# Two-layer graph and mixture-of-experts network: the last layer's norm, top-two routing, ranks and scatter done by pairs of tiles inside the graph convolution's products

### Which function is being tuned?

```python
def _L1_gnn_ref(x, adj, W, b):
    deg = adj.sum(axis=1)
    dis = (deg + EPS) ** (-0.5)
    a_norm = dis[:, None] * adj * dis[None, :]
    h = a_norm @ x
    return h @ W.T + b

def _moe(x, Wg, W1, b1, W2, b2):
    ...
    probs = jax.nn.softmax(x_flat @ Wg, axis=-1)
    vals, idx = jax.lax.top_k(probs, K)                       # K = 2, 32 experts
    vals = vals / jnp.clip(vals.sum(-1, keepdims=True), 1e-09)
    a = idx.reshape(BTK)
    oh = jax.nn.one_hot(a, N, dtype=jnp.int32)
    rank = jnp.cumsum(oh, axis=0) - oh                        # earlier tokens of the same expert
    pos = jnp.take_along_axis(rank, a[:, None], axis=1)[:, 0]
    keep = pos < C                                            # capacity
    dest = jnp.where(keep, a * C + pos, N * C)
    token = jnp.arange(BTK) // K
    buf = jnp.zeros((N * C, D), x.dtype).at[dest].set(x_flat[token], mode='drop')
    ...                                                       # experts on buf, then gather and weigh

x = x + _L0_gnn_ref(_layernorm(x, axis=-1), adj, ...)
x = x + _L0_ffn_ref(_layernorm(x, axis=-1)[None], ...)[0]
x = x + _L1_gnn_ref(_layernorm(x, axis=-1), adj, L1_gnn_W, L1_gnn_b)
x = x + _L1_ffn_ref(_layernorm(x, axis=-1)[None], L1_ffn_Wg, ...)[0]
```

### Which lines change?

`conv_aggregate`, the following `normalise` and `route_two` become one stage, `conv_route`, with its loops unrolled. The tiles are handled in 13 pairs. While TensorE makes the products of tile t, a pair that was finished before goes through its steps: transposes of pair p inside tile 2p+2 (after block 23), its gate products inside tile 2p+3 (after block 6), its two rank products inside tile 2p+4 (after block 6). Norm, exponentials, top two, counts and slots follow on VectorE and ScalarE between their work for the products, and GpSimd scatters each pair when its slots are known. The running counts are carried from pair to pair. The zeroing of the slots (11 transfers) now starts with this stage. The new function reads the same values and does the same arithmetic for each token; only the final weights and bypass flags are still made for all tiles at the end.

```diff
--- before.py
+++ after.py
-def conv_aggregate(core, A, dis, Yhi, Ylo):
...
-def route_two(core, A, XT, XM, buf, slot_to, slot_from, weight, bypass):
...
+def conv_route(core, A, dis, Yhi, Ylo, XM, buf, slot_to, slot_from, weight, bypass):
...
+        acc = [st.ps(f"cr_acc{s}", [P, 512])[:, 0:D] for s in range(2)]
+        turn = st.ps("cr_turn", [P, KD, 2, P])
+        logits = st.ps("cr_logits", [P, 2, E2])
+        ranks = st.ps("cr_ranks", [P, 2, E2])
...
         @block.sync
         def _(sp):
...
+            for t in range(T):
+                if t > 1:
+                    sp.wait_ge(lo_done, t - 1)
+                sp.dma_start(adj[t % 2][:, :, :], A["adjT"][t, :, :].rearrange("p (t n) -> p t n", t=T)).then_inc(loaded[t % 2], 16)
+                if t == 1:
+                    sp.dma_start(w[:, :, :], A["L1_ffn_Wg"].rearrange("(k p) e -> p k e", p=P)).then_inc(w_loaded, 16)
         @block.tensor
         def _(pe):
...
+            def transposes(p):
+                pe.wait_ge(staged, p + 1)
+                if p:
+                    pe.wait_ge(copied, p)
+                for q in range(2):
+                    for k in range(KD):
+                        done = pe.transpose(turn[:, k, q, :], XM[:, 2 * p + q, k * P:(k + 1) * P], core.ident[:, :])
+                done.then_inc(turned, 1)
+            def gate(p):
+                pe.wait_ge(copied, p + 1)
+                if p:
+                    pe.wait_ge(shifted, p)
+                else:
+                    pe.wait_ge(w_loaded, 16)
+                for q in range(2):
+                    for k in range(KD):
+                        done = pe.matmul(logits[:, q, :], xt[:, k, q * P:(q + 1) * P], w[:, k, :], start=(k == 0), stop=(k == KD - 1))
+                done.then_inc(weighed, 1)
+            def rank(p):
+                pe.wait_ge(listed, p + 1)
+                if p:
+                    pe.wait_ge(positioned, p)
+                else:
+                    pe.wait_ge(built, 6)
+                pe.matmul(ranks[:, :, :], before[:, :], both[p % 2][:, :, :], start=True, stop=False)
+                pe.matmul(ranks[:, :, :], ones[:, :], sofar[p % 2][:, :, :], start=False, stop=True).then_inc(ranked, 1)
+            def product(t, tiles):
+                s = t % 2
+                for j in tiles:
+                    for a, y in ((hi, Yhi), (lo, Yhi), (hi, Ylo)):
+                        done = pe.matmul(acc[s], a[s][:, j, :], y[:, j, :],
+                                         start=(j == 0 and a is hi and y is Yhi), stop=(j == T - 1 and y is Ylo))
+                return done
+            FIRST, SECOND = 6, 23
+            for t in range(T + 3):
+                if t < T:
+                    pe.wait_ge(lo_done, t + 1)
+                    if t > 1:
+                        pe.wait_ge(added, t - 1)
+                    product(t, range(0, FIRST))
+                if t % 2 == 0 and 0 <= t // 2 - 2 < PAIRS:
+                    rank(t // 2 - 2)
+                if t % 2 == 1 and t >= 3:
+                    gate((t - 3) // 2)
+                if t < T:
+                    product(t, range(FIRST, SECOND))
+                if t % 2 == 0 and 0 <= t // 2 - 1 < PAIRS:
+                    transposes(t // 2 - 1)
+                if t < T:
+                    product(t, range(SECOND, T)).then_inc(prod, 1)
         @block.scalar
         def _(act):
...
+            def high(t):
+                act.wait_ge(loaded[t % 2], 16 * (t // 2 + 1))
+                if t > 1:
+                    act.wait_ge(prod, t - 1)
+                act.activation(hi[t % 2][:, :, :], adj[t % 2][:, :, :], ACT.Copy).then_inc(hi_done, 1)
+            high(0)
+            for t in range(T + 3):
+                if t + 1 < T:
+                    high(t + 1)
+                if t % 2 == 0 and 0 <= t // 2 - 1 < PAIRS:
+                    p = t // 2 - 1
+                    pair = slice(2 * p, 2 * p + 2)
+                    act.wait_ge(spanned, p + 1)
+                    act.activation(root[:, pair], var[:, pair], ACT.Sqrt).then_inc(root_done, 1)
+                    act.wait_ge(turned, p + 1)
+                    if p:
+                        act.wait_ge(weighed, p)
+                    act.activation(xt[:, :, :], turn[:, :, :, :].rearrange("p k q c -> p k (q c)"), ACT.Copy).then_inc(copied, 1)
+                if t % 2 == 1 and t >= 3:
+                    p = (t - 3) // 2
+                    act.wait_ge(shifted, p + 1)
+                    act.activation(e[p % 2][:, :, :], e[p % 2][:, :, :], ACT.Exp).then_inc(expd, 1)
         @block.gpsimd
         def _(pool):
...
+            for p in range(PAIRS):
+                pool.wait_ge(positioned, p + 1)
+                for t in (2 * p, 2 * p + 1):
+                    for k in range(K2):
+                        pool.indirect_dma_start(buf, bass.IndirectOffsetOnAxis(slot_to[:, k, t:t + 1], 0), XM[:, t, :], None,
+                                                bounds_check=SLOTS - 1, oob_is_err=False).then_inc(placed, 16)
             pool.wait_ge(placed, 16 * T * K2)
...
+            def low(t):
+                s = t % 2
+                dve.wait_ge(hi_done, t + 1)
+                dve.tensor_tensor(lo[s][:, :, :], adj[s][:, :, :], hi[s][:, :, :].bitcast(F32), ALU.subtract).then_inc(lo_done, 1)
+            def add(t):
+                dve.wait_ge(prod, t + 1)
+                dve.scalar_tensor_tensor(core.X[:, t, :], acc[t % 2], dis[:, t:t + 1], core.X[:, t, :], ALU.mult, ALU.add).then_inc(added, 1)
+                dve.wait_ge(added, t + 1)
+                then(dve.bn_stats(core.stats[:, t, :], core.X[:, t, :]))
+            def spans(p):
+                pair = slice(2 * p, 2 * p + 2)
+                then(*[dve.bn_aggr(mv[:, t, :], core.stats[:, t, :]) for t in (2 * p, 2 * p + 1)])
+                dve.tensor_scalar(var[:, pair], mv[:, pair, 1], 1e-5, None, ALU.add).then_inc(spanned, 1)
+            def norm(p):
+                pair = slice(2 * p, 2 * p + 2)
+                dve.wait_ge(root_done, p + 1)
+                then(dve.reciprocal(rstd[:, pair], root[:, pair]))
+                then(*[dve.tensor_scalar(XM[:, t, :], core.X[:, t, :], mv[:, t, 0:1], rstd[:, t:t + 1], ALU.subtract, ALU.mult)
+                       for t in (2 * p, 2 * p + 1)])
+                dve.sem_inc(staged, 1)
+            def shift(p):
+                pair = slice(2 * p, 2 * p + 2)
+                dve.wait_ge(weighed, p + 1)
+                then(dve.tensor_reduce(top[:, pair], logits[:, :, :], AX.X, ALU.max))
+                dve.tensor_tensor(e[p % 2][:, :, :], logits[:, :, :], top[:, pair].unsqueeze(2).broadcast_to([P, 2, E2]),
+                                  ALU.subtract).then_inc(shifted, 1)
+            def choose(p):
+                s = p % 2
+                pair = slice(2 * p, 2 * p + 2)
+                dve.wait_ge(expd, p + 1)
+                then(*[dve.max(best[:, 2 * p + q, :], e[s][:, q, :]) for q in range(2)])
+                then(*[dve.max_index(index[:, 2 * p + q, :], best[:, 2 * p + q, :], e[s][:, q, :]) for q in range(2)])
+                then(dve.tensor_copy(indexf[:, pair, :], index[:, pair, :]))
+                then(*[dve.tensor_tensor(chosen[s][:, k, :, :], iota[:, :, :], indexf[:, pair, k:k + 1].broadcast_to([P, 2, E2]), ALU.is_equal)
+                       for k in range(K2)])
+                then(dve.tensor_tensor(both[s][:, :, :], chosen[s][:, 0, :, :], chosen[s][:, 1, :, :], ALU.add))
+                then(dve.tensor_tensor(both[s][:, :, :], both[s][:, :, :], valid[:, pair].unsqueeze(2).broadcast_to([P, 2, E2]), ALU.mult))
+                if p:
+                    then(dve.tensor_tensor(sofar[s][:, 0, :], sofar[1 - s][:, 1, :], both[1 - s][:, 1, :], ALU.add))
+                else:
+                    then(dve.memset(sofar[s][:, 0, :], 0.0))
+                then(dve.tensor_tensor(sofar[s][:, 1, :], sofar[s][:, 0, :], both[s][:, 0, :], ALU.add))
+                dve.sem_inc(listed, 1)
+            def place(p):
+                s = p % 2
+                pair = slice(2 * p, 2 * p + 2)
+                dve.wait_ge(ranked, p + 1)
+                then(*[dve.tensor_tensor(at_rank[:, k, :, :], chosen[s][:, k, :, :], ranks[:, :, :], ALU.mult) for k in range(K2)])
+                then(dve.tensor_reduce(pos[:, :, pair], at_rank[:, :, :, :], AX.X, ALU.add))
+                then(dve.tensor_scalar(keep[:, :, pair], pos[:, :, pair], float(CAP), None, ALU.is_lt))
+                then(dve.tensor_tensor(keep[:, :, pair], keep[:, :, pair], valid[:, pair].unsqueeze(1).broadcast_to([P, K2, 2]), ALU.mult))
+                then(dve.scalar_tensor_tensor(dest[:, :, pair], indexf[:, pair, 0:K2].rearrange("p t k -> p k t"), float(STRIDE), pos[:, :, pair], ALU.mult, ALU.add),
+                     dve.tensor_scalar(nowhere[:, :, pair], keep[:, :, pair], -NOWHERE, NOWHERE, ALU.mult, ALU.add))
+                then(dve.tensor_tensor(dest[:, :, pair], dest[:, :, pair], nowhere[:, :, pair], ALU.add))
```

(151 more changed lines are left out.)

### What did one profiled run look like?

One profiled execution on the slowest core, in us unless ns is written; L12 is line 12 of the kernel. 1 busy time (PEld: TensorE's weight loads), 2 busy tenths in 40 slices (PEclk: granted clock), 3 DMA queues, 4 the chain that ended last, 5 costly groups with the idle time before them and its releaser, 6 DMA issues. The chain is left out here.

```text
span 4304.3 us, 67569 instructions
## 1 busy us (share of the span) xinstructions
PE 3752.1 (87%) x20000; PEld 2801.4 (65%) x20000; DVE 2586.4 (60%) x4489; ACT 1667.6 (39%) x2699; POOL 1157.5 (27%) x1044
## 2 busy tenths in 40 slices
PE   4999886899999999999999999993999987993471
PEld 3888642466666666666666666652999986992471
DVE  4788565867676776767767776444344445443364
ACT  2777542043444433434344344443333333320350
POOL 0000000043333333434334343440222221003215
PEclk8999887599999999999999999995999998995695
DMA  3333159110101001010010100002211112533464
GB/s 105 113 125 119 58 175 280 29 31 5 42 6 41 5 6 42 6 41 6 4 44 4 43 4 6 1 0 65 66 56 61 54 49 101 188 127 115 146 206 114
DMA packets 168610, 289.47 MB, mean 67 GB/s; under 512 B 47747, under 2 KB 144373, under 8 KB 159490
## 3 DMA queue, kind: packets, MB, share of 16 engines
q1 hardware_dynamic: 156348, 253.58, 19.1%
q0 software_dynamic: 12112, 34.08, 2.5%
HBM read 214.88 MB, written 72.97 MB: 67 GB/s over the span
## 5 line engine op out<-in xcount | busy, mean ns | idle before, releaser
L1334 ACT ACTIVATE at_P<-at_S 128x512 f32<-128x512 f32 x1352 | 808.9, 598 | 922.0 <-PE at_S L1381 804.8
L1207 DVE TENSOR_REDUCE at_part<-at_T 128x512 f32 (+1 forms) x1092 | 745.3, 690 | 407.8 <-PE at_T L1358 406.2
L1192 POOL TENSOR_TENSOR at_even<-at_even,at_P 128x512 f32<-128x512 f32 x568 | 735.2, 1294 | 808.2 <-ACT at_P L1334 802.1
L1396 PE MATMUL at_UR<-at_P,at_V 128*64 128x512 f32 x2496 | 598.9, 596 | 0.0
L1381 PE MATMUL at_S<-at_Qhi,at_Khi 98*128 (+1 forms) x1248 | 523.9, 420 | 1.4 <-ACT at_P L1334 1.4
L1381 PE MATMUL at_S<-at_Qlo,at_Khi 98*128 (+1 forms) x1248 | 488.9, 392 | 0.0
L1381 PE MATMUL at_S<-at_Qhi,at_Klo 98*128 (+1 forms) x1248 | 488.0, 391 | 0.0
L1358 PE MATMUL at_T<-at_Khi,at_Qhi 98*128 (+1 forms) x1092 | 425.3, 400 | 0.0
L1220 DVE TENSOR_TENSOR at_odd<-at_odd,at_P 128x512 f32<-128x512 f32 x560 | 403.8, 721 | 27.2 <-ACT at_P L1334 7.2
L1396 PEld LDWEIGHTS at_UR<-at_P,at_V 128*64 128x64 f32 x2496 | 182.6, 137 | 357.4 <-issue 331.8
L1381 PEld LDWEIGHTS at_S<-at_Qhi,at_Khi 98*128 98x128 f32 x1248 | 234.5, 188 | 124.8 <-issue 87.2
(11 more groups left out here) (310 smaller groups left out, 7062.1 us busy)
## 6 DMA issues: line engine op xcount, KB each, us to landing
ga_adj<-in_adj_dram SPq DMA_DIRECT2D x26, 1664.0 KB, 7.0
ca_adj<-in_adjT_dram SPq DMA_DIRECT2D x26, 1664.0 KB
ed_rows<-combine SPq DMA_DIRECT2D x52, 512.0 KB, 3.7
es_w<-in_L_ffn_W_dram SPq DMA_DIRECT2D x64, 256.0 KB
qc<-lu_hilo SPq DMA_DIRECT2D x32, 416.0 KB, 4.6
kc<-lu_hilo SPq DMA_DIRECT2D x32, 416.0 KB, 4.4
slots_in<-rt_zero POOLq DMA_DIRECT2D x11, 768.0 KB, 14.0
es_x<-slots_in SPq DMA_DIRECT2D x32, 264.0 KB
```

Of the source, the lines that this page charges most:

```text
L1192: pool.tensor_tensor(even[:, :], even[:, :], Pr[slot_p(kind, j)][:, :], ALU.add).then_inc(even_sum, 1)
L1207: dve.tensor_reduce(part[:, at, n:n + 1].rearrange("p a t -> p (a t)"), Tp[slot][:, :], AX.X, ALU.max).then_inc(top_part, 1)
L1334: act.activation(Pr[slot_p(kind, j)][:, :], Sp[slot_s(kind, j)][:, :], ACT.Exp, scale=SCALE).then_inc(expd, 1)
L1396: done = pe.matmul(Up[half * UP:(half + 1) * UP, :], V[b][:, j, :], Pr[slot_p(kind, j)][:, :], start=(j < 2), stop=(j >= T - 2))
```

### How long did it take before?

| | before |
|---|---|
| median of 3 runs | 4306.13 us (4297.44 to 4307.08) |
| profiled execution | 4305.97 us, span 4304.3 us |
| TensorE busy (matmul) | 3752.1 us, 87% |
| VectorE busy | 2586.4 us, 60% |
| ScalarE busy | 1667.6 us, 39% |
| GpSimd busy | 1157.5 us, 27% |
| granted TensorE clock, mean of the span | 0.919 |
| granted TensorE clock, 3270 to 3850 us (graph convolution) | 0.95 |
| granted TensorE clock, 3900 to 3920 us (gate products, top two) | 0.50 |
| data moved from 3270 to 3850 us, and from 3900 to 3920 us | 103 GB/s, 221 GB/s |

### Faster or slower?

Run time went down by 2.5%.

The changed kernel takes 4193.52 us, the median of four runs (4188.0 to 4198.29), against 4303.18 us of the kernel before. The ratio is 0.9746, with a 95% interval of 0.9728 to 0.9764: faster by 2.5%, about 110 us. The profiled execution has a span of 4190.9 us, 113.4 us less than before.

The account below looks back on a forecast made before the run. TensorE was taken to pace the convolution, with a serial 160 us stretch behind it that the change mostly hides. From 4306 us, 124 us saved and 34 us given back made 4216 us, range 4195 to 4243 us.

Parts of the forecast that it names:

- the start of its sum, 4306 us: Whole kernel: the time before the change, from which the forecast subtracts 124 us saved and adds 34 us given back.
- the collision of the zeroing transfers with the exposed first adjacency load: Start of the convolution: zeroing transfers collide with the first adjacency load, whose wait is exposed, giving back 7 us.
- The added products with their waits: Inside the convolution, twelve pairs' products in TensorE's stream: gate 11 us, transposes and ranks 13 us, waits between them 3 us.
- What bounds the stage: Graph convolution: TensorE sets the pace, waiting once, 16.9 us, for the adjacency's low part; behind it everything runs serially.
- The length of a tile: Inside the convolution: a tile's 78 products take about 22 us, against 3.6 us for VectorE's largest operation.
- What is saved behind the last product: Last convolution product to first expert product: a stretch of 160 us shrinks to 36 us, saving 124 us.
- The last pair's own chain: Behind the last convolution product: statistics, root with table load, norm, transposes, gate, top two, rank and slots take 17 us.
- The 3 us for waits between them: Inside the convolution: TensorE's waits between the added transposes, gate and rank products of twelve pairs, 3 us.
- The strongest way to the other side: Inside the convolution: in-order engines stall TensorE 10 us per pair, 130 us more, about 4346 us; chance of slower 0.03.

### Why the prediction had the direction and the mechanism right and the size too small

The prediction was 4216 us with a range of 4195 to 4243 us; measured were 4193.5 us, 1.5 us below the range. It forecast a saving of 90 us where 110 us came; the remaining 3 us of the miss are the start of its sum, 4306 us, for which the median with one more run is 4303.2 us. What failed is what the hiding was said to cost. The largest wrong term is the collision of the zeroing transfers with the exposed first adjacency load, put at 7 us without a row behind it: it cost nothing. The added products with their waits, put at 27 us, cost 20.7 us. The larger misses all lay on the same side, too little saved or too much given back, and so they added up.

The main cause of the outcome is that a stretch in which TensorE stood nearly idle, 160.0 us between the last convolution product and the first expert product, has shrunk to 31.7 us, because norm, routing and all but the last scatters now run beside products that TensorE makes anyway. Three runs show it. With the scatters alone put back to the end the kernel took 4254.2 us, 60.7 us more: 48 scatters of 0.98 us with gaps of 0.3 us. With the same steps by pairs but all of them behind the convolution it took 4285.1 us, 91.5 us more, so that everything but the hiding (the cut into pairs, the merged stage, the earlier zeroing) is worth 18 us together. And with the pairs' products placed too early inside the tiles (gate and ranks behind the first of 26 blocks instead of the sixth, transposes behind the second instead of the 23rd) it took 4302.5 us in a single execution: they ran inside the convolution as before, but stalled TensorE, and the convolution grew by 103.9 us.

Point by point:

- **What bounds the stage.** It was said that TensorE sets the pace of the convolution and that everything behind it is serial. Both hold. With 96 gate matmuls more the convolution grew by 9.7 us, 0.10 us each.
- **The length of a tile.** It was said that a tile's 78 products take about 22 us. They take 9.5 us: 246.1 us for 26 tiles. The 285 ns of a matmul's record were multiplied by 78, but the records overlap, and not by a little as was said ahead of the forecast: in the timeline a product starts every 0.12 us. This step failed, though no term of the sum used it; it was the ground for dismissing the stalls.
- **What is saved behind the last product.** The forecast was 124 us, a remaining stretch of 36 us. The trace has 128.3 us and 31.7 us: 17.1 us from the last product to the end of the scatters' issue, where 22.1 us were estimated, and 14.6 us from there to the expert product, where 13.6 us were taken over. The last pair's own chain took 12.3 us, where 17 us were estimated. The estimate had the root's table load on the path; ScalarE had made that load of 1.28 us while TensorE finished the tile, and the root took 0.20 us. The rest of the 17 us had been set by single steps that were not listed, so it can't be said which of them was too long.
- **The pairs' products inside the convolution.** Forecast 27 us, measured 20.7 us. There are 188 such matmuls inside it (the transposes and gates of twelve pairs, the ranks of eleven), 0.11 us each. The 3 us for waits between them were not there at all. By the run with the gate products made twice the gates' share is 9.7 us, where 11 us were forecast, which leaves 11.0 us for transposes and ranks, where 13 us were forecast. The gate was scaled by a clock of 0.95, which had been read from 3270 to 3850 us as if that were the convolution; most of that window is the stages ahead of it. From 3619 to 3865 us the granted clock was 0.99 already before (and 166 GB/s were moved, not 103).
- **The zeroing transfers.** The forecast was 7 us of collision with the first adjacency load, whose wait is exposed. No row stood behind it, and it is the step that failed most: TensorE's wait at the start was 16.8 us and had been 16.9 us. GpSimd issues the first zeroing transfer at 3606.1 us, 1.2 us behind the first adjacency load, and ScalarE waited 8.3 us for that load where it had waited 8.4 us. The second load did collide, and ScalarE began its split 2.0 us later than before (3618.16 against 3616.15 us), but TensorE still had nearly a whole tile, 9.5 us, to do before it needed it. That the first load escaped because it was issued first is read from the order of issue alone; it was not tried.
- **The stage behind.** Nothing was forecast, and 5.9 us were gained from the experts to the end (279.2 to 273.3 us). The kernels with the scatters held back, with the pairs behind and with the gate twice needed 277.1, 277.7 and 277.6 us, the one with the products placed early 274.3 us, after idle times of TensorE of 83.6, 22.0, 21.4 and 21.8 us ahead of it; so the idle time is not the cause. In 20 us windows of that stage each trace shows some at a granted clock of 0.69 to 0.91 and the others at 1.00, in other places each time. Over the first nine such windows the mean granted clock was 0.96 in the changed kernel and 0.95 with the products placed early, the two shortest; it was 0.94 with the scatters held back, 0.93 with the gate twice, and 0.92 with the pairs behind and in the kernel before. So the dips of the clock go with these differences; that they make up all of the 5.9 us is not shown, and what places them stays open.
- **The strongest way to the other side**, engines in order stalling TensorE for 10 us a pair, with 4346 us. It did not happen, but the margin is not the one that was argued. In the changed kernel the norm of a pair is ready 7.6 us after the end of the tile before, and its transposes, behind 69 products of 0.12 us and four rank matmuls, start some 8.5 us after it: 0.9 us of margin, not the many that a tile of 22 us would leave. With them placed early as said above, TensorE waited 81.2 us, lost another 25 us to a clock of 0.88 instead of 0.99, and the gain was gone. Where the pairs' products stand is what makes the change work.

Added up, against the forecast saving of 90 us: 13 us that were not given back (7 of zeroing, 6 of products and waits), 4 us more saved behind the last product, 6 us in the stage behind. That gives the 113 us of the profiled executions; the medians give 110 us.

### What carries over to other kernels?

Serial work behind a stage that one engine sets is worth its length minus the last part's own chain and minus what it adds to that engine's stream: here 20.7 us of products bought 128 us. Without the hiding the same parts gave 18 us; placing each part's products behind the time at which their input is ready gave the rest, and that time has to be compared with the spacing of products in the timeline, not with the mean length of their records. Here transfers issued 1.2 us behind the exposed load did not delay it, but the next one, so price a collision by the load that is actually exposed.

### What did the runs show of the hardware that was not expected?

A scatter that GpSimd begins while VectorE is in its long subtraction, which has two inputs in SBUF, is held until the subtraction has ended. In the changed kernel the fourth scatter of ten of the 13 pairs takes four times as long as the others:

```profile
3734.81 0.98 POOL L2078 DMA_INDIRECT slots_in<-XM,slot_to  x1 [0.30 <-issue]
...
3735.68 3.62 DVE L2097 TENSOR_TENSOR cr_lo<-cr_adj,cr_hi 128x3328 fp32r<-128x3328 f32 x1
3736.09 4.05 POOL L2078 DMA_INDIRECT slots_in<-XM,slot_to  x1 [0.30 <-issue]
```

The scatter starts 0.4 us after the subtraction and ends 0.84 us after the subtraction's end at 3739.30 us, nearly its usual 0.98 us. In all ten pairs it starts 0.40 to 0.73 us behind the subtraction's start and ends 0.84 to 0.87 us behind its end. What counts is the order: the third scatter, which begins ahead of the subtraction and runs 0.1 to 0.4 us into it, takes its usual time, and with the gate products made twice the fourth began 0.16 to 0.50 us ahead of the subtraction in ten pairs and took 0.97 to 0.99 us. VectorE's 3.62 us are the same as without a scatter. With the scatters at the end, beside no such operation, all 52 took 984 ns on average. The Trainium skill states in "SBUF — State Buffer", section "Who interferes with whom", that a VectorE instruction with two SBUF inputs contends with a GpSimd instruction that reads SBUF; the rows agree if a scatter, whose offsets lie in SBUF, counts as one that reads it, which no run here shows by itself. The same section of the Trainium skill infers that such an operation does not stall a transfer that GpSimd issues; the scatters of 4.05 us show otherwise, and the measurement decides. Here it cost nothing, as GpSimd waited 181.9 us for slots in any case.

The second is the price of short waits: 78.8 us of waits at twelve pairs (81.2 us less the last pair's 2.4 us, as in the changed kernel) cost TensorE another 25 us through its granted clock, 0.88 instead of 0.99 over the convolution.
